# Second product of group 22 as seven block products, and the loads and sums for the second batch pair moved inside group 23

**Profiler page.** One profiled execution on the slowest core, in us unless ns is written; L12 is line 12 of the kernel. 1 busy time (PEld: TensorE's weight loads), 2 busy tenths in 40 slices (PEclk: granted clock), 3 DMA queues, 4 the chain that ended last, 5 costly groups with the idle time before them and its releaser, 6 DMA issues.

```text
span 1054.5 us, 13654 instructions
## 1 busy us (share of the span) xinstructions
PE 1047.5 (99%) x4675; PEld 867.3 (82%) x4675; DVE 722.5 (69%) x1020; ACT 473.1 (45%) x901; POOL 587.6 (56%) x577
## 2 busy tenths in 40 slices
PE   9999999999999999999999999999999999999998
PEld 7888888888888888888888888888887888888886
DVE  3735263396555555655688888886697888887868
ACT  3545445454333432433454534444544444333765
POOL 0565774641340531522688977766897876673406
PEclk9999999999999999999999999999999999999999
DMA  7456730101122232111153444344866433335834
GB/s 280 137 165 208 230 110 1 60 1 46 67 83 95 86 120 76 44 62 31 40 185 115 134 118 133 112 125 122 335 217 216 133 120 121 106 114 172 327 81 160
DMA packets 88212, 134.10 MB, mean 127 GB/s; under 512 B 7376, under 2 KB 53200, under 8 KB 87632
## 3 DMA queue, kind: packets, MB, share of 16 engines
q1 hardware_dynamic: 87568, 132.18, 37.7%
q10 hardware_dynamic: 576, 1.05, 0.3%
HBM read 98.34 MB, written 34.87 MB: 126 GB/s over the span
## 4 chain that ended last, share of the span: by engine, by line
PE 93%; DVE 3%; DMA 2%; issue 1%; ACT 0%; POOL 0%; SPq 0%; DVEq 0%; ACTq 0%; POOLq 0%
PE bank L926 31%; PE bank L927 30%; PE bank L928 30%; DMA piece_raw<-adapter_dram 1%; DVE c_T_f L1588 1%; PE bank L1149 1%; PE bank L983 1%; DMA acc<-xT_dram 1%; DVE acc L1732 0%; DVE acc L1665 0%; PE bank L952 0%; DMA y_kept<-acc 0%; DVE H_lo L1640 0%; SPq L516 0%; DVE u_t L1654 0%
## 5 line engine op out<-in xcount | busy, mean ns | idle before, releaser
L721 POOL TENSOR_TENSOR left_x<-rawX,left_x 128x256 fp32r<-128x256 f32 x144 | 131.8, 916 | 156.4 <-ACT left_x L1211 156.3
L1665 DVE TENSOR_TENSOR acc<-bank,acc 128x512 f32<-128x512 f32 x136 | 91.9, 687 | 49.5 <-PE bank L928 49.1
L1724 DVE TENSOR_TENSOR acc<-bank,acc 128x512 f32<-128x512 f32 x166 | 107.0, 683 | 17.0 <-PE bank L928 14.6
L926 PE MATMUL bank<-H_hi,W_hi 128*128 128x512 f32 x304 | 118.5, 390 | 0.0
L928 PE MATMUL bank<-H_hi,W_lo 128*128 128x512 f32 x304 | 118.4, 390 | 0.0
L927 PE MATMUL bank<-H_lo,W_hi 128*128 128x512 f32 x304 | 118.4, 390 | 0.0
L926 PE MATMUL bank<-x_T_hi,left_x 128*128 128x512 f32 x256 | 99.9, 390 | 0.1
L928 PE MATMUL bank<-x_T_hi,left_x 128*128 128x512 f32 x256 | 99.7, 390 | 0.0
L927 PE MATMUL bank<-x_T_lo,left_x 128*128 128x512 f32 x256 | 99.7, 390 | 0.0
L1654 DVE TENSOR_TENSOR u_t<-bank,s_t 128x512 f32<-128x512 f32 x64 | 44.0, 688 | 78.7 <-PE bank L928 76.6
L721 POOL TENSOR_TENSOR left_c<-rawC,left_c 128x256 fp32r<-128x256 f32 x96 | 90.6, 944 | 2.5 <-ACT left_c L1211 2.5
(11 more groups left out here) (224 smaller groups left out, 2825.9 us busy)
## 6 DMA issues: line engine op xcount, KB each, us to landing
ring<-w_kept SPq DMA_DIRECT2D x91, 256.0 KB, 2.7
rawX<-mW_dram SPq DMA_DIRECT2D x16, 512.0 KB, 4.0
rawC<-mW_dram SPq DMA_DIRECT2D x16, 512.0 KB, 4.9
w_kept<-mod_hi SPq DMA_DIRECT2D x7, 896.0 KB, 4.4
w_kept<-mod_lo SPq DMA_DIRECT2D x7, 896.0 KB, 7.3
xT_raw<-xT_dram SPq DMA_DIRECT2D x4, 1024.0 KB, 8.7
x_raw<-x_dram SPq DMA_DIRECT2D x4, 1024.0 KB, 6.1
rawX<-cW_dram SPq DMA_DIRECT2D x8, 512.0 KB, 3.7
```

The costliest lines, as they stand in the source:

```text
L721: pool.tensor_tensor(dst, src, f32(hi), ALU.subtract).then_inc(done, 1)
L926: pe.matmul(tile, sh, mh, start=first_one and n == 0, stop=False, skip_group_check=joined_group)
L1665: op = dve.tensor_tensor(dst, src, dst, ALU.add)
L1724: dve.tensor_tensor(dst, src, dst, ALU.add).then_inc(summed, 1)
```

**Old kernel.**

| what | value |
|---|---|
| median of 3 runs | 1055.6 us (1055.45 to 1055.94) |
| profiled execution: its own time | 1056.31 us |
| profiled execution: span | 1054.5 us |
| PE busy | 1047.5 us (99%), 4675 matmuls |
| DVE busy | 722.5 us (69%) |
| ACT busy | 473.1 us (45%) |
| POOL busy | 587.6 us (56%) |
| granted TensorE clock | 9 in every one of the 40 slices |

**Task.**

```python
attn_out = softmax_attention(x) @ Wp + bp
cms_out = gelu(attn_out @ cW1 + cb1) @ cW2 + cb2 + target_embed
concat = jnp.concatenate([attn_out, cms_out], axis=-1)
modifier = gelu(concat @ mW1 + mb1) @ mW2 + mb2
out = jnp.clip(x + cms_out + modifier, 0.0, 1.0)
```

**Modification.** Group 22 joins the run of groups whose second product is seven block products. Its pieces are therefore worked off inside group 23 by `seven_group(23)` on VectorE, and `FOUR`, the list of the groups with plain output tiles, is now 23 and 31. The loads of `cms_home` and the first two of `x1_home` are issued later, behind the refills of the ring for steps 0 to 2; three sums (T1, T2, T4) of the c operands and the low part of T2 are placed between the steps. The last join of group 23, `join(23, JC12)`, now stands in group 24, where the code before had a line for it already. The weight split of group 23 (`second_hi`, `second_lo`) moves to the start of group 24, behind `gelu(23, C12)`.

```diff
-        RUNS = (range(16, 22), range(24, 31))
+        RUNS = (range(16, 23), range(24, 31))
...
-                    k = ((3, 2, 0, 1, 3, 0, 1) if n - j == 35 else (2, 3, 0, 1, 2, 0, 1))[j]
+                    k = (2, 3, 0, 1, 2, 0, 1)[j]
...
                     refill(g - 1, *range(0 if g > MOD0 + 1 else 2, 3))
                     load_staged(g)
+                    if g == 23:
+                        sp.wait_ge(made, products(g, 1))
+                        cms_home(0, B11, B21)
+                        cms_home(1, T3, B22)
+                        x1_home(0)
+                        x1_home(1)
                     if g in PIECE_GROUPS:
                         load_piece(g - 3)
                     refill(g - 1, 3, 4)
                     if g in FOUR:
                         load_second(second_set(g))
                     refill(g - 1, 5)
-                if g == 23:
-                    sp.wait_ge(made, products(g, 0))
-                    cms_home(0, B11, B21)
-                    sp.wait_ge(made, products(g, 1))
-                    cms_home(1, T3, B22)
-                    for i in range(2):
-                        x1_home(i)
-                    load_piece(g - 3)
...
                 if g == 23:
                     co_hi(1, T2)
-                if g == 23:
-                    second_hi(second_set(g))
                 gelu(g, C21)
...
                 add_step(p, 4)
+                if g == 23:
+                    co_sum(1, T1)
+                    co_sum(1, T2)
                 join(g, JC21)
                 add_step(p, 5)
+                if g == 23:
+                    co_sum(1, T4)
                 if g == 25:
                     add_staged(g, step(p, 5, 1))
                 gelu_low(g, C22)
-                join(g, JC12)
+                if g == 23:
+                    co_lo(1, T2)
+                else:
+                    join(g, JC12)
                 add_step(p, 6)
```

**Predicted.** The prediction took TensorE to bound the kernel. Waits of 1 us before step 6, 5 on the weights and 1 for the queue, less 1.35 saved, made about 5.5 us slower: 1061.1 us, range 1057.8 to 1065.0.

**Effect.** Slower: a run takes 0.94% more time than it did.

The kernel after the change takes 1065.71 us (median of 3 runs, 1064.49 to 1065.82) against 1055.6: a ratio of 1.0094, 95% interval 1.008 to 1.0107. It is slower by 10.1 us, 0.7 us above the upper end of the predicted range.

A forecast was written before the change was run, and what follows sets the result against it.

The forecast's parts named there:

- The saving: TensorE in group 23: 6 matmuls fewer take 1.35 us off its stretch, all that the change removes.
- whatever it saves counts: TensorE, busy throughout groups 22 and 23, bounds the kernel, so its 1.35 us saved shortens the time.
- The wait before step 6: Group 23: two sums delay VectorE's add of step 5 by 2.4 us; TensorE waits about 1 us, plus 1 for loads.
- the queue: Ring's last refill in group 23 lands later behind the operands' loads: 0 to 3 us more, 1 in the sum.
- VectorE's own share: Group 23: two sums ahead of step 5's add make it 2.4 us later, so TensorE waits about 1 us.
- The wait on the weights: Group 24: split weights ready 10.5 us in, where TensorE wants them 5.4 us in; a wait of about 5 us.

**Why the prediction had the direction right and the size too small.**

The forecast was slower by 5.5 us, to 1061.1, in a range of 1057.8 to 1065.0. Measured was 1065.7, slower by 10.1 us and outside the range.

**The main cause.** Making group 22's second product out of block products keeps the small ring buffers in use until late in group 23. The weights for group 23's output tiles share that memory, so they can be split only after the last block product, and the change puts the split at the head of group 24, behind a late join on VectorE, two gelus on ScalarE and a row of left operands on GpSimd. On its own this costs more than the loads do: with the c loads put back to their old place the kernel still took 1063.7 us, 7.8 above the kernel before, and TensorE stood 7.4 us for the weights; with ScalarE's high part ahead of the gelus, and the loads left late, it took 1060.7 us, 4.8 above, without any wait on the weights. The loads are the second cause: issued 7.3 us later (742.04 against 734.73), they hold up both VectorE's sums (2.98 us idle) and the ring's last refill (10.49 us to land against a median of 2.6), and TensorE stands 5.0 us. The two overlap: the later TensorE comes to the weights, the less it waits there. With both mended, and GpSimd's low part moved forward too, the time was 1057.1 us, 1.1 above the kernel before.

**The saving.** The prediction took 1.35 us for 6 matmuls fewer. That is right for the stretch: 4669 matmuls instead of 4675, and 6 x 0.227 = 1.36 us. That it counts at the end, "whatever it saves counts", is not shown: with nearly all new waits removed, the kernel was still 1.1 us over the median of the kernel before in the same series (1055.97), and its slowest execution, the one profiled, shows TensorE standing 1.4 us in group 25 for an accumulator whose load landed 1.7 us later than before the change. What delayed that load was not tested.

**The wait before step 6, put at 1 us for VectorE and 1 us for the queue.** This step failed. It was 5.0 us. The prediction took the landing time of one c load, 6.6 us, and put 0 to 3 us on the ring's last refill behind it, 1 in the sum. What sets the refill is the work queued ahead: the seven loads of 512 KB that landed between 748 and 758 us, a piece and the refill itself are 4 MB, and at the 399 GB/s of that stretch they take 10 us. Issued ahead of the x loads, the same refill landed 4.8 us sooner. And VectorE's own share was put down to its extra sums; with the loads on time, the add behind the first two of these sums ended at 753.49 and held nothing up. The late add came from the late loads; with the refill alone moved forward, TensorE still stood 2.9 us for it.

**The half clock.** A term for it was missing in the sum. After the 5.0 us wait the granted clock was 0.57 on average for 3.98 us, which cost 1.7 us.

**The wait on the weights, put at 5 us.** The mechanism was right: VectorE's tail, its join, two gelus, the high part, the low part. The prediction had 10.5 us from the start of group 24 to ready weights: about 4 until the join starts and 6.5 from there. Alone, with the loads in time, the join started 5.15 us into group 24 and the weights were ready 7.8 us later, which gave 7.4 us of wait, so the term was too small by 2.4. It left out the left operands that GpSimd makes ahead of the low part: with the loads in time and the high part early, they alone kept the low part 3.9 us late. In the changed kernel only 3.5 us of it show, since TensorE comes later itself.

So 1 + 5 + 1 - 1.35 should have been 5.0 + 1.7 + 3.5 - 1.35 = 8.85 for the profiled execution (8.2 measured there). That the sum came within 4.6 us of the measured time is in part luck: the term for the weights was larger than what showed, and made up for some of what the ring and the clock lacked.

**What to carry to other kernels.**

When a group of work takes a cheaper form, look at which buffers the new form holds longer, and follow what had been prepared in them through every in-order queue that now runs later: here one split was late on three engines in turn, and mending one only showed the next. Estimate a transfer by the bytes queued ahead of it, not by its own landing time, and issue a small refill with a near deadline ahead of large loads with a far one. And before a saving on the bounding engine is counted at the end, look for the next load that is only just on time: here one already held TensorE for 0.3 us before the change.

**What was not expected of the hardware.**

A single wait of TensorE also costs clock. Behind the 5.0 us wait matmuls of 512 columns started 0.43 us apart instead of 0.227, until 762.1 us, which is the lower of the two levels, 1.2 GHz. Rows of the timeline of TensorE after the change:

```profile
753.01 0.39 PE L926 MATMUL bank<-c_B_hi,left_c 128*128 128x512 f32 x1
758.35 0.55 PE L924 MATMUL bank<-T_hi,ring 128*128 128x512 f32 x1 [4.96 <-DMA ring<-w_kept]
758.70 0.63 PE L925 MATMUL bank<-T_lo,ring 128*128 128x512 f32 x1
759.12 0.63 PE L926 MATMUL bank<-T_hi,ring 128*128 128x512 f32 x1
...
762.10 0.39 PE L924 MATMUL bank<-x_B_hi,left_x 128*128 128x512 f32 x1
```

The Trainium skill, page "TensorE: Matmul & The Clock Gate", Part 1, names these two levels, 1.2 GHz idle and 2.4 GHz busy; the starts here agree with them. The fall did not follow the length of a wait alone: past the first microseconds it came after waits of 4.96, 4.67, 7.39, 3.93, 5.72 and 2.86 us in these kernels (after the last of them 1.0 us late), and did not come after one of 3.48 us, nor after those of 1.4 us or less.
